# Inverse roots through logarithm and exponential, attention masks as paired row tiles, and a changed order of loads

### What is the reference?

```python
x = x + _dwconv(x, lpu_w)
...
qn = q / jnp.maximum(jnp.linalg.norm(q, axis=-1, keepdims=True), 1e-12)
kn = k / jnp.maximum(jnp.linalg.norm(k, axis=-1, keepdims=True), 1e-12)
scale = jnp.exp(jnp.minimum(logits_scale, jnp.log(jnp.float32(100.0))))
attn = jnp.einsum('bhid,bhjd->bhij', qn, kn) * scale[None]
...
bias = 16.0 * jax.nn.sigmoid(bias)
attn = attn + bias[None]
attn = (attn.reshape(Bw // nW, nW, nh, N, N) + mask[None, :, None]).reshape(-1, nh, N, N)
attn = jax.nn.softmax(attn, axis=1)
o = jnp.einsum('bhij,bhjd->bhid', attn, v).transpose(0, 2, 1, 3).reshape(Bw, N, C)
o = o @ out_w.T
...
x = rs1[None, :, None, None] * x_temp + _ln_nchw(o, gamma1, beta1)
h = jnp.einsum('bchw,oc->bohw', x, pw1_w)
h = h + _dwconv(h, dw_w)
h = sr_scale * jnp.square(jax.nn.relu(h)) + sr_bias
y = jnp.einsum('bchw,oc->bohw', h, pw2_w)
return rs2[None, :, None, None] * x + _ln_nchw(y, gamma2, beta2)
```

### What does the change do?

Each square root followed by a reciprocal (head norms, the two layer norms, batch norms) becomes a logarithm and an exponential with the factor -0.5, both on ScalarE and from one table, which is loaded by hand before its users; the sigmoid's table is loaded between. The masks are written as two row groups of 64 partitions, one copy of 64 columns for all heads, and are added with row-tiled matmuls in place of matmuls over 128 rows and 256 columns each; image 0's first masks come before its positions. The taps of the first dense group are loaded right behind the attention pack; the feed-forward pack is split into `ffn` and `depth`. The exponents of the adder weights and the raw copy of image 1 change places on VectorE. Image 1's head norms come later on TensorE, two of its four norm spreads are row tiles, and one `keep_warm` grows from 8 to 10 while one of 2 goes.

```diff
-    "ffn": [("wo", C), ("pw1", HID), ("dwc", HC * TAPS), ("pw2", HC * C)],
+    "ffn": [("wo", C), ("pw1", HID)],
+    "depth": [("dwc", HC * TAPS), ("pw2", HC * C)],
...
@@ SyncE
             sp.dma_start(tiles["attn"][:, :], dram["attn"]).then_inc(attn_in, 16)
+            taps_of = dram["dw"].rearrange("(m n) -> m n", m=len(DENSE[0]))
+            sp.dma_start(ffw[:, 0].rearrange("p t o -> p (t o)"), taps_of[0].partition_broadcast(C)).then_inc(dw_in[0], 16)
 
             sp.wait_ge(tab_act, 1)
             sp.dma_start(postab.rearrange("s p n -> p s n"), ptab[:, :].rearrange("p (s n) -> p s n", s=2)).then_inc(tab_out, 16)
             sp.wait_ge(tab_out, 16)
             spread_table(sp).then_inc(pos_in, 16)
             sp.wait_ge(pos_in, 16)
-            taps_of = dram["dw"].rearrange("(m n) -> m n", m=len(DENSE[0]))
-            sp.dma_start(ffw[:, 0].rearrange("p t o -> p (t o)"), taps_of[0].partition_broadcast(C)).then_inc(dw_in[0], 16)
             sp.dma_start(tiles["ffn"][:, :], dram["ffn"]).then_inc(ffn_in, 16)
             sp.dma_start(ffw[:, 1].rearrange("p t o -> p (t o)"), taps_of[1].partition_broadcast(C)).then_inc(dw_in[1], 16)
-            for name, s in (("adder", adder_in), ("late", late_in)):
+            for name, s in (("depth", depth_in), ("adder", adder_in), ("late", late_in)):
...
@@ GpSimd
             pool.wait_ge(mask_in, 16)
-            pool.wait_ge(zeroed, 13)
-            pool.tensor_copy(mask_b[0:C - WT, :], mask_raw).then_inc(mask_pool, 1)
-            pool.wait_ge(mask_pool, 1)
+            pool.tensor_copy(mask_b[:, :], mask_raw).then_inc(mask_pool, 1)
...
+            centre(0)
+            pool.wait_ge(zeroed, 12)
             for b in range(B):
                 if b == 0:
                     pool.wait_ge(x1_dve, 1)
...
-            centre(0)
             pool.wait_ge(ffn_in, 16)
             pool.wait_ge(rnorm_dve, 2)
             fuse(0)
...
@@ ScalarE
-            act.dma_start(mask_raw, dram["mask"]).then_inc(mask_in, 16)
+            regions = dram["mask"][0:C - WT, 0:2 * PAIR + WT]
+            act.dma_start(mask_raw, bass.AP(regions.tensor, regions.offset, [[0, 2]] + [list(n) for n in regions.ap])).then_inc(mask_in, 16)
+            act.preload_act_table_set("natural_log_exp_and_others")
...
+            act.preload_act_table_set("sigmoid_and_others")
             act.wait_ge(tab_pe, 1)
             act.activation(ptab[:, :], PB[0:WS * SIDE, 3, 0:NH * WS], ACT.Sigmoid).then_inc(tab_act, 1)
             act.wait_ge(zeroed, 6)
-            act.activation(bn_sd, par[:, COL["v"]:COL["v"] + BNS], ACT.Sqrt, bias=eps_bn).then_inc(sd_act, 1)
-            act.wait_ge(zeroed, 8)
+            act.preload_act_table_set("natural_log_exp_and_others")
+            own.link(act.activation(bn_ln, par[:, COL["v"]:COL["v"] + BNS], ACT.Ln, bias=eps_bn))
+            act.activation(bn_t, bn_ln, ACT.Exp, scale=-0.5).then_inc(bn_ready, 1)
...
             def deviations(b):
                 act.wait_ge(nrm_pe, b + 1)
-                act.activation(rnorm[:, b], PB[:, 6, C + C * b:2 * C + C * b], ACT.Sqrt).then_inc(nrm_act, 1)
+                own.link(act.activation(rnorm[:, b], PB[:, 6, C + C * b:2 * C + C * b], ACT.Ln, bias=eps_n))
+                act.activation(rnorm[:, b], rnorm[:, b], ACT.Exp, scale=-0.5).then_inc(nrm_act, 1)
...
             deviations(1)
-            act.activation(junk, junk, ACT.Exp)
...
             act.activation(wo_mean[:, :], wo, ACT.Copy, scale=1.0 / C)
+            act.wait_ge(depth_in, 16)
...
-            act.activation(junk, junk, ACT.Sqrt)
+
+            def inverse_deviation(b, k):
+
+                own.link(act.activation(ln_r[:, b], bank(b, k)[:, 0:2], ACT.Ln, bias=eps_ln))
+                act.activation(ln_r[:, b], ln_r[:, b], ACT.Exp, scale=-0.5).then_inc(rec_act, 1)
...
-                act.activation(ln_r[:, b], bank(b, 0)[:, 0:2], ACT.Sqrt, bias=eps_ln).then_inc(sd_ln_act, 1)
+                inverse_deviation(b, 0)
...
@@ VectorE
             def norms(b):
                 dve.wait_ge(nrm_act, b + 1)
-                own.link(dve.reciprocal(rnorm[:, b], rnorm[:, b]))
                 dve.tensor_scalar(rnorm[:, b], rnorm[:, b], 1.0 / NORM_MIN, None, ALU.min).then_inc(rnorm_dve, 1)
...
             norms(0)
-            raw_products(1)
+            exponents()
             normalise(0)
             dve.wait_ge(maskl_pool, 1)
             half_masks(0)
+            raw_products(1)
             norms(1)
...
-            def norm1(b):
-                dve.wait_ge(sd_ln_act, b + 1)
-                dve.reciprocal(ln_r[:, b], ln_r[:, b]).then_inc(rec_dve, 1)
...
             half_masks(1)
-            row_sums(0, range(0, 1))
-            exponents()
-            row_sums(0, range(1, 2))
+            row_sums(0)
             head_total(0)
...
@@ TensorE
-            def masks(b, some):
+            def masks(b, some, first=False):
 
                 for p in range(2):
                     for r in some:
-                        mm(bank(b, r)[:, 256 * p:256 * p + 256], mask_keys[:, p], mask_rows[:, 256 * r:256 * r + 256], start=False, stop=False, skip_group_check=True)
+                        lo = WT * (r % 2)
+                        mm(bank(b, r)[:, 256 * p:256 * p + 256].rearrange("k (h i) -> k h i", h=HG), mask_keys[lo:lo + WT, p],
+                           mask_rows[lo:lo + WT].unsqueeze(1).to_broadcast([WT, HG, WT]), start=first and p == 0, stop=False, tile_position=(lo, 0), skip_group_check=True)
...
             head_norms(0)
-            keep_warm(0, 2)
+            pe.wait_ge(mask_pool, 1)
+            masks(0, (0, 1), first=True)
             queries_keys(1)
             pe.wait_ge(qk_dve, 1)
             spread_norms(0)
             pe.wait_ge(keys_act, 4)
-            pe.wait_ge(mask_pool, 1)
             pe.wait_ge(pos_in, 16)
-            positions(0, (0, 1))
-            masks(0, (0, 1))
-            head_norms(1)
+            positions(0, (0, 1), first=False)
             pe.wait_ge(kn_dve, 1)
             positions(0, (2, 3))
+            head_norms(1)
             masks(0, (2, 3))
...
             pe.wait_ge(exp_act, RG)
-            keep_warm(3, 8)
+            keep_warm(3, 10)
             less_maximum(1)
```

More of the change, by code:

```diff
@@ L61 @@
 POINT_ORDER, POINTS_AHEAD = (1, 2, 0, 3), (2, 6)
-LN_EPS, BN_EPS, NORM_MIN = 8e-8, 1e-5, 1e-12
+LN_EPS, BN_EPS, NORM_MIN, SUM_MIN = 8e-8, 1e-5, 1e-12, 1e-35
 ROOT2 = float(np.float32(math.sqrt(2.0)))
@@ L149, in build @@
         pos_keys, pos_rows = sb("pos_keys", [C, PAIR]), sb("pos_rows", [C, WS, NH // 2, WS])
-        mask_b = sb("mask_b", [C, 2 * PAIR + NH * WT], BF16)
-        mask_keys, mask_rows = mask_b[:, 0:2 * PAIR].rearrange("k (p m) -> k p m", p=2), mask_b[:, 2 * PAIR:2 * PAIR + NH * WT]
+        mask_b = sb("mask_b", [C, 2 * PAIR + WT], BF16)
+        mask_keys, mask_rows = mask_b[:, 0:2 * PAIR].rearrange("k (p m) -> k p m", p=2), mask_b[:, 2 * PAIR:2 * PAIR + WT]
         pw2m, pw2c = sb("pw2m", [C, HC, C]), sb("pw2c", [C, HC, C])
@@ L161, in build @@
         small = sb("small", [C, 64])
-        bn_sd, bn_t, bn_scale, bn_bias, bn_nscale = (small[:, 6 * i:6 * i + 6] for i in range(5))
-        lscale, eps_bn, eps_ln, one, y_bias, q_bias, o_bias, junk, mean_w = (small[:, 30 + i:31 + i] for i in range(9))
+        bn_ln, bn_t, bn_scale, bn_bias, bn_nscale = (small[:, 6 * i:6 * i + 6] for i in range(5))
+        lscale, eps_bn, eps_ln, one, y_bias, q_bias, o_bias, eps_n, mean_w = (small[:, 30 + i:31 + i] for i in range(9))
         maskl, pw2_mean = small[:, 40:40 + HG], small[:, 44:44 + HC]
@@ L187, in build @@
         head_sums = products[:].rearrange("p b t y x -> p b (t y x)")[:, :, 0:4 * PX].rearrange("p b (s n) -> p b s n", s=2)
-        spans = products[:].rearrange("p b t y x -> p (b t y x)")[:, 2 * PAIR + NH * WT:2 * PAIR + NH * WT + WS * SIDE * WS].rearrange("p (x k r) -> p x k r", x=WS, r=SIDE)
-        mask_raw = products[:].rearrange("p b t y x -> p (b t y x)")[0:C - WT, 0:2 * PAIR + NH * WT]
+        spans = products[:].rearrange("p b t y x -> p (b t y x)")[:, 2 * PAIR + WT:2 * PAIR + WT + WS * SIDE * WS].rearrange("p (x k r) -> p x k r", x=WS, r=SIDE)
+        mask_raw = products[:].rearrange("p b t y x -> p (b t y x)")[:, 0:2 * PAIR + WT]
         h2 = sb("h2", [C, HC, B, PX])
@@ L225, in build @@
         PB = ctx.enter_context(nc.psum_tensor("PB", [C, 8, NPX], F32))
-        early_in, cpb_in, attn_in, ffn_in, adder_in, late_in, narrow_in, tab_out, pos_in, mask_in, stored = (
-            sem(n) for n in ("early_in", "cpb_in", "attn_in", "ffn_in", "adder_in", "late_in", "narrow_in", "tab_out", "pos_in", "mask_in", "stored"))
+        early_in, cpb_in, attn_in, ffn_in, depth_in, adder_in, late_in, narrow_in, tab_out, pos_in, mask_in, stored = (
+            sem(n) for n in ("early_in", "cpb_in", "attn_in", "ffn_in", "depth_in", "adder_in", "late_in", "narrow_in", "tab_out", "pos_in", "mask_in", "stored"))
         dw_in = [sem(f"dw_in{m}") for m in DENSE[0]]
@@ L233, in build @@
```

(85 more changed lines are left out.)

### What does the profiler show before the change?

The page is one execution under the profiler, slowest core; times in us unless marked ns, Lnnn a source line. Parts: engine busy times, 40 slices in busy tenths (PEclk is TensorE's granted clock), DMA queues, the critical chain, the costliest instruction groups (busy, mean ns, idle before and its releaser), DMA issues.

```text
span 166.7 us, 3347 instructions; the slowest of 8 cores (161.6 to 166.7 us)
## 1 busy us (share of the span) xinstructions
PE 155.8 (93%) x1317; PEld 102.6 (62%) x1317; DVE 129.7 (78%) x321; ACT 100.4 (60%) x217; POOL 26.8 (16%) x51
## 2 busy tenths in 40 slices
PE   6989999489899999999999999999999997999993
PEld 2577665156589788855556544367765652768782
DVE  1798779995968999967479997499999995442792
ACT  3885649343315134534369997499999994531270
POOL 8396016390000004000000000000000001520000
PEclk9999999956999999999999999959999999999999
DMA  4602699100000000000000000000000000000001
GB/s 102 159 15 63 133 259 314 57 0 4 0 4 0 4 0 0 0 0 0 4 2 0 4 0 0 0 0 4 2 0 4 0 0 0 2 6 0 0 0 63
DMA packets 2163, 5.02 MB, mean 30 GB/s; under 512 B 481, under 2 KB 1187, under 8 KB 2147
## 3 DMA queue, kind: packets, MB, share of 16 engines
q1 hardware_dynamic: 1919, 4.37, 9.6%
q10 hardware_dynamic: 228, 0.43, 1.0%
HBM read 4.48 MB, written 0.32 MB: 29 GB/s over the span
## 4 chain that ended last, share of the span: by engine, by line
PE 76%; DVE 18%; issue 2%; ACT 2%; POOL 0%; DVEq 0%; POOLq 0%
PE PB L1280 19%; PE PB L1270 14%; DVE conv L864 6%; PE PB L1050 5%; PE PB L1246 4%; PE PB L1407 3%; DVE x L719 3%; PE PB L1177 2%; DVE products L816 2%; PE PB L1312 2%; PE PB L1111 2%; PE PB L1448 2%; PE PB L1167 1%; PE PB L1456 1%; PE PB L1479 1%
## 5 line engine op out<-in xcount | busy, mean ns | idle before, releaser
L929 DVE TENSOR_SCALAR prob<-t,adder_pack 128x512 f32<-128x512 f32 (+1 forms) x86 | 33.1, 467 | 0.4 <-PE PB L1280 0.3
L1280 PE MATMUL PB<-products,adder_pack 128*32 128x512 f32 x104 | 30.7, 620 | 0.4 <-ACT products L617 0.4
L1280 PE MATMUL PB<-prob,adder_pack 128*32 128x512 f32 x152 | 31.0, 624 | 0.0
L617 ACT ACTIVATE products<-PB,n3a 128x512 f32<-128x512 f32 x52 | 30.2, 821 | 0.5 <-DVE t L976 0.5
L1270 PE MATMUL PB<-prob,adder_pack 128*32 128x512 f32 (+1 forms) x110 | 20.8, 561 | 0.0
L1270 PE MATMUL PB<-products,adder_pack 128*32 128x512 f32 (+1 forms) x66 | 19.6, 555 | 0.0
L1280 PEld LDWEIGHTS PB<-prob,adder_pack 128*32 128x32 f32 x152 | 14.4, 113 | 8.3 <-DVE prob L929 4.7
L929 DVE TENSOR_SCALAR prob<-t2p,adder_pack 128x512 f32<-128x512 f32 x45 | 17.9, 481 | 0.1
L617 ACT ACTIVATE products<-t2p,n2a 128x512 f32<-128x512 f32 x27 | 16.8, 714 | 1.5 <-issue 1.5
L1246 PE MATMUL PB<-x2p,ffw 128*128 128x256 f32 x72 | 17.4, 382 | 0.0
L1050 PE MATMUL PB<-zeros 128*128 128x512 bf16 x40 | 13.0, 449 | 1.3 <-POOL zeros L394 1.3
(11 more groups left out here) (288 smaller groups left out, 281.9 us busy)
## 6 DMA issues: line engine op xcount, KB each, us to landing
ffw<-in_dw SPq DMA_DIRECT2D x2, 576.0 KB, 8.2
late_pack<-in_late SPq DMA_DIRECT2D x1, 864.0 KB, 12.2
ffn_pack<-in_ffn SPq DMA_DIRECT2D x1, 594.0 KB, 9.0
adder_pack<-in_adder SPq DMA_DIRECT2D x1, 407.5 KB, 10.9
attn_pack<-in_attn SPq DMA_DIRECT2D x1, 386.0 KB, 7.3
products<-in_mask ACTq DMA_DIRECT2D x1, 320.0 KB, 6.8
x_raw<-in_x SPq DMA_DIRECT2D x2, 128.0 KB, 2.9
pos_rows<-postab SPq DMA_DIRECT2D x1, 256.0 KB, 3.5
```

The costliest lines, as they stand in the source:

```text
L617: act.activation(slot[:, 0:PX] if len(src.shape) == 2 else slot, src, ACT.Abs, bias=bias, scale=0.5).then_inc(unit_act, 1)
L929: dve.tensor_scalar(slot[:, 0:PX] if len(src.shape) == 2 and src.shape[-1] == PX else slot, src, w, None, ALU.max).then_inc(unit_dve, 1)
L1280: ins = mm(PB[P1 * j:P1 * j + P1, 3], sel32[:, P1 - 1 - u % P1:2 * P1 - 1 - u % P1], slot, start=False, stop=False, tile_position=(0, P1 * ...
```

### What were the times without the change?

| | before |
|---|---|
| median of 3 runs | 168.64 us (168.46 to 169.66) |
| the profiled execution's own time | 168.51 us |
| its span, slowest core (7) | 166.7 us |
| spans of the eight cores | 166.2, 161.6, 162.9, 166.0, 162.4, 164.5, 162.5, 166.7 us |
| granted clock of the same cores, mean | 0.979, 1.0, 1.0, 0.979, 1.0, 0.99, 1.0, 0.969 |
| busy on core 7: TensorE, VectorE, ScalarE, GpSimd | 155.8, 129.7, 100.4, 26.8 us |
| queue of SyncE: the two loads of dense taps, median to landing | 576 KB each, 8.2 us |
| the feed-forward pack | 594 KB, 9.0 us |
| the attention pack | 386 KB, 7.3 us |
| the mask | 320 KB, 6.8 us |
| position table spread, median to landing | 256 KB, 3.5 us |

### What was expected?

Up to 46 us a chain across TensorE, VectorE and ScalarE was the bound, not throughput. Savings of 0.9, 0.9, 2.1 and 1.2 us made 5.1 us off core 7: 163.5 us, range 160.5 to 167.3.

### Faster or slower?

Run time went down by 3.7%.

| | before | after |
|---|---|---|
| median of 4 runs each | 168.55 us (168.38 to 169.66) | 162.46 us (162.21 to 162.87) |
| ratio, 95% interval | | 0.9628 (0.9582 to 0.9673) |
| spans of the eight cores | 161.6 to 166.7 us | 159.7 to 160.4 us |
| slowest core's span | 166.7 us (core 7) | 160.4 us (core 0) |

The kernel is 6.1 us faster. The spans say more than the median: the core that was fastest before gained 1.5 us (core 1, 161.6 to 160.1), the slowest 6.6 us (core 7, 166.7 to 160.1). The change took away a loss that only some cores had, and one core's loss sets the time.

A forecast was written before the change was run, and what follows sets the result against it.

The forecast's parts named there:

- The hold: Image 0's softmax: an addition slowed by GpSimd's tap multiplication; moving that product under the PSUM-reading maxima was to save 2.1 us.
- The half clock: TensorE at half clock from 34 to 38 us, costing 1.9 us; earlier image 1 scores and more warming save 1.2 us.
- The forecast's own check: Core 1, thought free of both losses, is 4.7 us ahead at the fourth warming group and would gain about 1.8.
- Up to the first scores: Chain before the first scores: reciprocal becomes a shorter exponential, masks go earlier, keys skip a copy's wait; 0.9 us saved.
- The exponents: Image 0's softmax on VectorE: the adder weights' exponents, 0.44 us twice, leave it, saving 0.9 us.
- The way to the other side: Taps' load queued ahead of the position table's store: table and scores 3 us later, TensorE at half clock, 170.5 us.

### Why was the prediction right, and where it was too small?

The forecast was 163.5 us (160.5 to 167.3), made of 0.9 us up to the first scores, 0.9 us for the exponents, 2.1 us for a held addition and 1.2 us for the half clock; 162.46 us was measured, 6.1 us off in place of 5.1.

**The main cause: GpSimd's product of the first taps no longer runs beside VectorE's work on SBUF.** With the new loads alone, every other part as before, the kernel took 164.22 us against 168.5, 4.3 of the 6.1 us. With the old loads and the product left out it took 164.25 us. So what the loads changed is when the product runs: at 20.6 us on core 0, under maxima read from PSUM, in place of 22 to 26 us.

On core 7 of the kernel before the product started at 25.49 us and an addition of two SBUF operands at 25.99 us, and the addition ended 0.55 us behind the product, after 2.77 us in place of 0.69. With the loads put back in the changed kernel it also went the other way: on core 6 an addition had begun at 26.12 us, and the product that began at 26.21 us took 3.09 us in place of 2.62. The Trainium skill, page "SBUF — State Buffer", section "SBUF: two separate sides", has VectorE and GpSimd share one port pair under an exclusive lock, kept for a whole instruction by whichever starts first: a GpSimd instruction, or a VectorE one in a mode that uses two ports or, against a GpSimd instruction that reads SBUF, with two SBUF inputs. The traces agree in both cases.

**The hold: right.** 2.1 us were forecast for the addition that GpSimd's product held up. The new loads alone gave 4.3 us, eight more warming matmuls alone 2.2 us for the clock, which leaves 2.1 us.

**The half clock: right in kind, too small in size, and the step that failed.** The forecast put the full cost at 1.9 us and counted 1.2, without a reason beside that figure. Eight more warming matmuls in the kernel before, the hold left in, gave 2.2 us by themselves (166.33 us against 168.5). In the changed kernel no core kept a loss: all eight spans lie within 0.7 us, and the clock from 34 to 38 us is 1.00 on each. The 1.0 us between 1.2 and 2.2 is the whole of what the sum was short.

The forecast's own check pointed beyond it. Core 1 of the kernel before was 4.7 us ahead of core 7 at the warming matmuls that core 7 began at 40.36 us, and could gain 1.8 us more, 6.5 us together; the forecast stayed at 5.1 us since "some core will keep part of a loss", and none did. The check was too high in its turn: 0.67 us of the 4.7 was a head start of core 1, whose norms began at 14.63 us against 15.30 on core 7. Less that and the hold of 2.16 us, the lead leaves the 1.9 us. Nor was core 1 free of a hold, as the forecast had it: its three scalings took 1.28 us in place of 0.87.

The forecast expected the clock to stay up because image 1 is scored earlier and two more warming matmuls run. The warming matmuls and the shorter links do not carry that: with the loads put back both were in, and three cores still fell to 0.50 or 0.60 from 34 to 38 us; with the new loads alone neither was in, and all eight cores had 1.00. What kept the clock up was the product's place: with the new loads alone TensorE waited 0.89 us for image 1's maximum, in place of 2.96 us on core 7 before.

**Up to the first scores: right in sum, wrong in its parts.** 0.9 us was forecast, from shorter roots, a group of masks moved ahead and a copy out of the way. On core 0 the first scores began at 19.73 us in place of 20.75: 1.0 us, though VectorE's four-column copy there was held up 0.26 us by GpSimd's mask copy. Counted from the end of that copy it is 1.3 us, 6.96 in place of 8.24. With the roots put back it is 7.34 us, so they carry 0.4 of the 1.3 us; the reciprocal of 0.96 us became an exponential of 0.31 us, but TensorE, busy with image 1's queries and keys, took the norms only at 16.51 us. All roots together, later norms too, are worth 0.6 us by the medians: with them put back alone the kernel took 163.07 us.

**The exponents: about half.** 0.9 us was forecast. 0.87 us left the softmax of image 0, but VectorE then waits 0.35 and 0.29 us for ScalarE's exponentials. From the first scores to the step behind image 1's maximum the changed kernel takes 10.88 to 10.90 us, and the kernel that has only the new loads 11.35 or 11.36 us: 0.5 us. With the exponents alone put back, five cores that kept their clock took 0.5 us more as well. The remaining 0.7 us or so of the 1.76 us beside the loads goes to masks and order, by difference only; the 0.9 us that they carry up to the first scores, less the 0.26 us given back, is of that size. So the 1.8 us forecast for these two terms came out as a sum and not by their parts, which is luck in part.

**The way to the other side did not open.** The taps were feared to delay the position table by 3 us; the 170.5 us named for that case is worked out from no row. On core 0 its spreading began at 12.46 us and was through before its first use at 16.94 us; only cores 1 and 5 waited for it, 0.6 and 0.4 us, and both ended no later than the others.

### What carries over to other kernels?

When cores that run the same program differ by several microseconds, compare the duration of the same instruction across cores: one that is longer on some, here up to four times, with GpSimd busy beside it, is a hold that no row of idle time shows. Place GpSimd's long operations under VectorE steps that read PSUM, here by moving the loads of their data; moving the wait alone was not tried. A hold that leaves TensorE idle can cost as much again in granted clock, here 2.2 us beside 2.1, so price the two apart.

### What did the runs show of the hardware?

A four-column copy on VectorE, 0.17 us before, took 0.38 to 0.43 us on four of the changed kernel's eight cores, where GpSimd's mask copy of 0.45 to 0.56 us had begun ahead of it. Before, that mask copy took 1.34 us and began 0.12 or 0.13 us behind the start of VectorE's copy on all eight cores; what lets it begin ahead now was not tried by itself. VectorE's copy lies on the chain of the slowest core (start, us, engine, tile, line):

```profile
12.27 0.44 DVE x L729
```

The half clock came behind TensorE's idle time ahead of image 1's maximum: cores of the kernel before that waited 0.93 to 2.01 us kept 1.00 in 34 to 38 us, those that waited 2.34 to 2.98 us had 0.50 to 0.68; yet in the changed kernel with the exponents put back three waits of 1.65 to 2.17 us were followed by 0.50 to 0.57 from 32 to 34 us. What tells these cores apart was not settled.
